# Spike comparisons that read the second product's sums in PSUM, in an attention and feed-forward kernel

## The diff under test

ScalarE's copy and the buffer `y_in` go away, and the five comparisons read `p_y` in PSUM. The first waits for the fourth slice of the second product itself. The five stand in two quarters, three in the first and two in the second, and the final add comes in the quarter behind them. The first slice of the next group's second product waits for the fifth comparison instead of the copy. The first and the third slice of the second product stand one quarter later.

```diff
@@ -96,8 +96,8 @@
     T_V, T_XB = -10, -1
     T_DEV2, T_NORM2, T_XT2 = 15, 17, 18
     T_G = [20, 22, 24, 26]
-    T_H = [23, 25, 26, 29]
-    T_Y, T_LIF, T_FIN = 29, [31, 32, 33, 35, 37], 38
+    T_H = [24, 25, 27, 29]
+    T_LIF, T_FIN = [30, 30, 30, 31, 31], 32
 
 
     T_STATS1, T_DEV1, T_ONES, T_WO = -13, -12, -6, -2
@@ -165,7 +165,6 @@
         x2_hi = sb("x2_hi", [P, C, GT], F32R)
         x2_lo = sb("x2_lo", [P, C, GT], F32R)
         h_act = sb("h_act", [P, HBUF, 2, GT], F32)
-        y_in = sb("y_in", [P, GB, D], F32)
         spikes = sb("spikes", [P, GB, D], F32)
         w_sizes = [("k", C, D), ("q", C, D), ("v", C, D), ("o", C, D), ("fc", C, F), ("proj", FC, D)]
 
@@ -231,7 +230,7 @@
         xn2_done, xt2_done, xt2_hi, xt2_lo = (sem(n) for n in ("xn2_done", "xt2_done", "xt2_hi", "xt2_lo"))
         relu_done = sem("relu_done")
         g_done, sq_done, h_done = (sem(n) for n in ("g_done", "sq_done", "h_done"))
-        y_done, count_done, fin_done = (sem(n) for n in ("y_done", "count_done", "fin_done"))
+        count_done, fin_done = (sem(n) for n in ("count_done", "fin_done"))
         out_done = sem("out_done")
 
         def w_slice(w, n, s):
@@ -462,13 +461,6 @@
                         act.wait_ge(relu_done, i + 1)
                         nc.scalar.activation(h_act[:, i % HBUF, :, :], h_act[:, i % HBUF, :, :],
                                              ACT.Square).then_inc(sq_done, 1)
-                g = group_at(u, T_Y)
-                if g is not None:
-                    act.wait_ge(h_done, FI * (g + 1))
-                    if g:
-
-                        act.wait_ge(count_done, STEPS * g)
-                    copy(y_in[:, :, :], p_y[:, :, :]).then_inc(y_done, 1)
                 for kind in range(KINDS):
                     g = group_at(u, T_QK[kind] + 1)
                     if g is not None:
@@ -599,14 +591,14 @@
                         continue
                     if t:
                         dve.wait_ge(count_done, STEPS * g + t)
-                        ins = nc.vector.scalar_tensor_tensor(out=spikes[:, :, :], in0=y_in[:, :, :], scalar=LEVELS[t],
+                        ins = nc.vector.scalar_tensor_tensor(out=spikes[:, :, :], in0=p_y[:, :, :], scalar=LEVELS[t],
                                                              in1=spikes[:, :, :], op0=ALU.is_gt, op1=ALU.add)
                     else:
 
-                        dve.wait_ge(y_done, g + 1)
+                        dve.wait_ge(h_done, FI * (g + 1))
                         if g:
                             dve.wait_ge(fin_done, g)
-                        ins = nc.vector.tensor_scalar(spikes[:, :, :], y_in[:, :, :], LEVELS[t], None, ALU.is_gt)
+                        ins = nc.vector.tensor_scalar(spikes[:, :, :], p_y[:, :, :], LEVELS[t], None, ALU.is_gt)
                     ins.then_inc(count_done, 1)
 
             dve.wait_ge(ident_done, 1)
@@ -796,7 +788,7 @@
                         if g == 0 and i == 0:
                             pe.wait_ge(w_in["proj"], 16)
                         if i == 0 and g:
-                            pe.wait_ge(y_done, g)
+                            pe.wait_ge(count_done, STEPS * g)
                         pe.wait_ge(sq_done, FI * g + i + 1)
                         buf = (FI * g + i) % HBUF
 
```

## The computation

```python
x = x + xattn(layernorm(x), ctx, ctx, w_q, b_q, w_k, b_k, w_v, b_v, w_o, b_o)
# feed-forward, on xn = layernorm(x):
h = square(relu(einsum('bsd,fd->bsf', xn, W_fc)))      # F = 1024
y = einsum('bsf,df->bsd', h, W_proj)                   # D = 256
def step(mem, _):                                      # BETA 0.9, THRESHOLD 1.0
    reset = spike_fn(mem - THRESHOLD)
    mem_new = BETA * mem + y - reset * THRESHOLD
    return mem_new, spike_fn(mem_new - THRESHOLD)
_, spks = scan(step, zeros_like(y), None, length=5)
x = x + sum(spks, axis=0) / 5
```

## Where the time went without the edit

| what | value |
|---|---|
| time, median of 3 runs (lowest to highest) | 305.51 us (304.23 to 305.63) |
| profiled execution: its own time; its span | 303.33 us; 301.5 us |
| TensorE matmuls (PE) busy | 236.5 us, 78% |
| VectorE (DVE) busy | 192.4 us, 64% |
| ScalarE (ACT) busy | 152.2 us, 50% |
| GpSimd (POOL) busy | 146.1 us, 48% |
| TensorE matmuls in 206 to 226 us, a stretch with all steps running | 18.52 of 20 us |
| VectorE in the same stretch | 16.12 of 20 us |

### One profiled run, no edit

How to read it: one execution, slowest core, us unless ns; L and a number is a source line. 1 busy time by engine, 2 the same in 40 slices (tenths; PEclk the granted TensorE clock), 3 DMA queues, 4 the chain that set the end, 5 groups by cost and what they waited for, 6 DMA issues and landing times.

```text
span 301.5 us, 5999 instructions
## 1 busy us (share of the span) xinstructions
PE 236.5 (78%) x2240; PEld 215.7 (72%) x2240; DVE 192.4 (64%) x389; ACT 152.2 (50%) x297; POOL 146.1 (48%) x207
## 2 busy tenths in 40 slices
PE   7542752687568469798999899899989989899990
PEld 7432642585556469798989798798978978798890
DVE  2361352539688598575878898788978657460615
ACT  4142133347446376666664766655564564444430
POOL 4617466154745838844593669386645523010000
PEclk9865597559799799999999999999999999999996
DMA  6879989159229419514920690078001001010111
GB/s 213 276 101 109 344 111 117 24 78 121 52 49 122 63 42 129 62 40 69 120 39 23 101 131 17 21 114 119 2 2 36 4 2 36 1 37 0 37 35 35
DMA packets 23949, 22.87 MB, mean 76 GB/s; under 512 B 2928, under 2 KB 23664, under 8 KB 23920
## 3 DMA queue, kind: packets, MB, share of 16 engines
q1 hardware_dynamic: 23104, 22.29, 42.7%
q10 hardware_dynamic: 816, 0.20, 0.5%
HBM read 7.60 MB, written 2.10 MB: 32 GB/s over the span
## 4 chain that ended last, share of the span: by engine, by line
PE 48%; DMA 17%; DVE 11%; SPq 9%; POOL 8%; issue 4%; ACT 2%; DVEq 0%; POOLq 0%; ACTq 0%
DMA Q<-parts 16%; PE p_y L807 15%; SPq L291 9%; PE p_g L742 4%; PE p_s L876 4%; PE p_g L743 4%; PE p_g L744 4%; PE p_mm L742 3%; DVE row_max L642 3%; PE p_mm L744 3%; PE p_mm L743 3%; PE p_t L751 3%; PE p_st L771 2%; POOL parts L418 1%; DVE qk_rest L672 1%
## 5 line engine op out<-in xcount | busy, mean ns | idle before, releaser
L642 DVE TENSOR_REDUCE row_max<-p_s 128x4 f32<-128x512 f32 x64 | 43.9, 686 | 51.4 <-PE p_s L876 50.3
L807 PE MATMUL p_y<-w_proj_raw,h_act 128*128 128x256 f32 x256 | 61.3, 383 | 0.0
L456 ACT ACTIVATE prob<-p_st 128x512 f32<-128x512 f32 x64 | 38.1, 595 | 24.7 <-PE p_st L771 22.6
L807 PEld LDWEIGHTS p_y<-w_proj_raw,h_act 128*128 128x128 f32 x256 | 46.3, 190 | 5.1
L876 PE MATMUL p_s<-K,Q 96*128 96x128 bf16 x256 | 28.2, 239 | 27.3 <-DMA Q<-parts 22.8
L876 PEld LDWEIGHTS p_s<-K,Q 96*128 96x128 bf16 x256 | 17.2, 106 | 33.6 <-DMA Q<-parts 24.9
L742 PE MATMUL p_g<-x_hi,w_fc_hi 128*128 128x256 f32 x128 | 39.2, 306 | 1.4 <-DVE x_lo L697 1.4
L377 POOL TENSOR_TENSOR prob<-prob 128x512 f16<-128x512 f32 x27 | 32.1, 1191 | 12.0 <-ACT prob L456 12.0
L743 PE MATMUL p_g<-x_lo,w_fc_hi 128*128 128x256 f32 x128 | 36.1, 282 | 0.0
L744 PE MATMUL p_g<-x_hi,w_fc_lo 128*128 128x256 f32 x128 | 36.1, 282 | 0.0
L703 DVE TENSOR_TENSOR prob<-prob 128x512 f16<-128x512 f32 x37 | 34.5, 933 | 0.0
(11 more groups left out here) (95 smaller groups left out, 585.4 us busy)
## 6 DMA issues: line engine op xcount, KB each, us to landing
K<-parts SPq DMA_DIRECT2D x48, 128.0 KB, 4.3
Q<-parts SPq DMA_DIRECT2D x48, 128.0 KB, 5.4
ctx_raw<-ctx_t SPq DMA_DIRECT2D x8, 256.0 KB, 3.2
out<-X SPq DMA_DIRECT2D x8, 256.0 KB, 2.1
X<-x SPq DMA_DIRECT2D x1, 1024.0 KB, 9.3
w_fc_raw<-wfc_t SPq DMA_DIRECT2D x1, 1024.0 KB, 5.3
w_proj_raw<-wproj_t SPq DMA_DIRECT2D x1, 1024.0 KB, 7.8
X<-x SPq DMA_DIRECT2D x1, 768.0 KB, 6.8
```

The lines of the kernel that those rows point to most:

```text
L456: nc.scalar.activation(prob[:, i % PB, :], p_st[:, :], ACT.Exp, scale=SCALE).then_inc(exp_done, 1)
L642: nc.vector.tensor_reduce(row_max[:, n % 3, HQ * q:HQ * (q + 1)], p_s[:, :, :], AX.X, ALU.max).then_inc(max_done, 1)
L807: last = nc.tensor.matmul(p_y[:, k, :], h_act[:, buf, j, toks], W_raw["proj"][:, 2 * i + j, :], start=2 * i + j == 0 and k == 0, stop=2 * ...
```

## Timing with the edit

Run time went up by 3.5%.

The changed kernel took 316.61 us (median of 4 runs, 313.39 to 317.86), the kernel before 305.57 us beside it: a ratio of 1.0349, with a 95% interval of 1.0257 to 1.0441. A second set gave 315.14 against 304.79 us, 1.0331 (1.0263 to 1.0399). The profiled execution took 315.55 us with a span of 313.7 us, so 12.2 us more span than before.

The account below looks back on a forecast made before the run. TensorE was taken as the bound in the changed stage, stopped only by short waits on VectorE. The terms, 6 + 1.5 + 1.4 - 4.5 - 1.8 - 0.35, were given as +2.2 us, so 307.6 us, range 302.5 to 311.5.

Parts of the forecast that it names:

- the wait for the fifth comparison: Before the first slice of the second product, TensorE waits for the fifth comparison: some 0.4 us each, 1.5 us lost.
- The burst of comparisons: Three comparisons behind a quarter's maxima delay the next maximum some 1.4 us; TensorE waits about 1.5 us in four groups: 6 us.
- The credit for qk_rest: With the comparisons gone from later quarters, half of the 3.7 us of waits for qk_rest, 1.8 us, is gained.
- TensorE's waits for `x_lo`: The third slice, now behind the next group's transposes, hides waits of 3.6 and 1.4 us: 4.5 us counted as gained.
- ReLU's wait: In the last two groups nothing stands between the first product's second and third slices, so this wait is open: 1.4 us lost.
- The end: Behind the last second product, ScalarE's 0.61 us copy goes; the first comparison takes 0.68 instead of 0.44 us: about 0.35 us gained.

## Review

### Why the prediction was wrong

The prediction forecast slower, at 307.6 us with a range up to 311.5; the kernel took 316.6 us. The direction and several terms held, but the cause that it named as the largest is not the one that costs the time. (Its terms add up to 2.25 us, which makes 307.8 us on the 305.5 us before, and not 307.6; nothing hangs on that.)

**The main cause.** Read from PSUM, the sums hold their only buffer until the fifth comparison is done, and TensorE's first slice of the next group's second product stands behind that. With all work at its changed place, but the comparisons on ScalarE's copy and the buffer free once copied, the kernel took 305.7 us (1.0068 of the kernel before, 1.0022 to 1.0115). With nothing added but the wait for the fifth comparison it took 312.0 us (1.0231, 1.0166 to 1.0295, on another chip). That one wait is worth about 5.0 us of the 10 to 11 us, by the difference of the two ratios.

**The step that failed: the wait for the fifth comparison.** The prediction priced it at 0.4 us in each of four groups, 1.5 us in all, and no row stood behind the 0.4. Seven first slices stand behind a fifth comparison. In the profiled execution of the changed kernel the first three wait 0.2 us or less, the next three 2.2, 2.2 and 0.9 us, and the last does not wait. So of the four waits that were priced three came out smaller and the fourth over five times as long, and two more, of 2.2 and 0.9 us, were not in the sum at all. While scores are due, TensorE has already waited 1.65 to 2.0 us in front of them in the quarter before and reaches the slice late. Once they are over, TensorE runs ahead, whereas VectorE, behind the two waits of 2.2 us, still has to finish an attention batch before it comes to the comparisons, and that lies open. The trace gives 5.5 us of idle time here, nearly four times the estimate.

**A term that was not in the sum: the clock.** Behind three of TensorE's waits the granted clock fell to 1.2 GHz: one of 3.6 us for the transfer of Q's parts, one of 1.66 us in front of the scores and one of 2.23 us for the fifth comparison. Each time about 1.7 us were lost, 5.1 us in the profiled execution, where the kernel before had the full 2.4 GHz from 106 to 290 us. The second execution of the change has two such stretches behind its waits. Eight matmuls of the second product took 3.53 us behind the wait of 2.23 us. When filler matmuls kept TensorE at work through three waits, the clock behind them stayed full (behind one of the three it had been full without them too), and the kernel took 311.6 us; its ratio, 1.0296 (1.0231 to 1.0361), overlaps that of the change, so the share of the clock in the median is shown by traces only. The Trainium skill, page "TensorE: Matmul & The Clock Gate", section "HAM oscillation — how this bites in real kernels", tells of waits for data that send the clock back to half rate, so that the next matmuls start slow; the trace agrees in the effect: the eight matmuls took 3.53 us behind such a wait and 1.95 us at full clock. The waits told of there are for transfers and longer than this one; here the clock fell behind one of 1.66 us too, and the measurement decides.

**A second term that was missing: what the moved first slice had covered.** In the first group it ran while the scores waited for the transfer of Q's parts. One quarter later it stands behind that transfer: the wait grew from 1.6 to 3.6 us, the clock fell behind it, and every kernel with the slice moved lost 3.0 to 3.6 us there, whatever the comparisons read and wherever they stood (1.9 us with fillers in the wait). Where the slice stayed in its place nothing was lost at that point. Some 1.4 us of it came back within three quarters in each of these kernels.

**The burst of comparisons: a wait of about the right size, put down to the wrong cause.** The burst was to cost 6 us: it would delay the maxima, and TensorE would wait 1.5 us for them in each of four groups. The maxima do come later, 4.31 us from one to the next, where 2.74 plus 1.4 had been forecast. TensorE does wait in front of the scores, 2.0, 1.7 and 1.65 us in three groups; behind the fourth burst no scores are left. But with the two slices moved alone, and the comparisons left in their old places, it waits 1.7, 1.6 and 1.8 us at the same three points, until the transfer of Q's parts has landed. With the comparisons moved alone the waits in front of the scores are 1.4 us in all, against 0.9 us before. So they come from the moved first slice, which used to run during that transfer, and the burst adds next to nothing to them.

**The credit for qk_rest: too small, and for the wrong reason.** TensorE's 3.7 us of waits for `qk_rest`, which VectorE computes from the query and key sums, were to shrink by half because the comparisons leave the later quarters. They went away altogether. With the comparisons moved alone all 3.7 us stay, with the slices moved alone they are gone: the third slice, one quarter later, now stands in front of the product that had to wait. From 140 us on, the waits in front of the scores (0.9 to 5.3 us) and these (3.7 us to none) nearly balance, a net of 0.7 us where 6 less 1.8 had been forecast. With both moves, but the comparisons on the copy, the kernel loses nothing in the three groups in the middle of the span.

**What held.** TensorE's waits for `x_lo`, the low part of the transposed tokens, 5.0 us, are gone, as 4.5 us had been credited, and with the slices moved alone they go too; 1.0 us of waits for the layer norm's output in front of the same transposes came in. ReLU's wait between the second and third slices of the first product is 1.4 us, as forecast. The end became 0.37 us shorter, for 0.35 forecast: the copy leaves the chain, and the first comparison takes 685 ns from PSUM where it took 418 ns from SBUF. The Trainium skill, page "VectorE: DVE Perf Modes", section "Why PSUM operands drop a tier", says that a PSUM operand holds fp32 work at the lowest rate, since PSUM offers VectorE one read port; the trace agrees.

**What stays open.** The changed kernel is about 3 us above the kernel that has the same wait but reads the copy (315.1 and 312.0 us in one set, intervals overlapping). A longer hold by the slower first comparison and a low clock behind a wait of 2.21 us are what its trace shows, but this was not taken apart. The moved comparisons alone gave 306.9 us, 1.0116 (1.0074 to 1.0158), and all of the loss in its profiled execution lies ahead of the first changed instruction, a part of it in a longer stretch at 1.2 GHz; a cost of the move is not shown.

### What to carry to other kernels

A copy out of PSUM that looks like wasted work may be what frees the buffer: before it is removed, ask how long the buffer is then held, who stands behind it, and ask it again at the end of the pipeline, where the engine that fills the buffer no longer waits for anything else. A wait on TensorE costs more than its length when the clock falls behind it, so a new wait of some 2 us should be priced with the slower matmuls that may follow. And a piece of work that runs inside a wait for a transfer is free only there; moved by one step it is paid in full. Where two things could end a wait, move them one at a time: here the wait that the burst was to cause was there without the burst.

### What the runs showed of the hardware

The clock did not follow the length of a single wait. It fell behind one of 1.66 us (at 186 us) and stayed up behind one of 2.04 us (at 158 us) and one of 2.21 us (at 242 us) in the same execution, and in the second set's execution it fell behind only one of two waits of 2.21 us. So executions of one kernel differ by how many such stretches they catch.

The four later comparisons were faster after the change, 690 ns against 914 on average, but not because they read PSUM. Moved to the same quarters and reading SBUF they took 692 ns:

```profile
L602 DVE SCALAR_TENSOR_TENSOR spikes<-y_in,spikes 128x512 f32<-128x512 f32 x32 | 22.2, 692 | 0.9
```

So the place made the difference. VectorE as a whole did not get lighter by it, with 192.9 us busy against 192.4: of the 7.2 us that these comparisons save, 2.2 go to the first comparison, which now reads PSUM, and 2.5 to the final add, which takes 996 ns on average and took 686 ns before.
